# A later output projection and whole-width V in the all-chunk attention, and 64-row tiles in the path attention's block steps

### What is the reference?

```python
def _L0_xattn_ref(v, k, q, wq, bq, wk, bk, wv, bv, wo, bo):   # v = k = ctx, 16 heads of depth 8
    qh = _split_heads(q @ wq + bq, B)
    kh = _split_heads(k @ wk + bk, B)
    vh = _split_heads(v @ wv + bv, B)
    logits = jnp.einsum('bhqd,bhkd->bhqk', qh, kh) / jnp.sqrt(jnp.float32(DEPTH))
    weights = jax.nn.softmax(logits, axis=-1)
    attn = jnp.einsum('bhqk,bhkd->bhqd', weights, vh)
    concat = attn.transpose(0, 2, 1, 3).reshape(B, S, D_MODEL)
    return concat @ wo + bo
...
    # path attention: 16 heads, each with two directions; wh are unit directions, bh = beta
    Mw = jnp.where(strict, jnp.einsum('bhtd,bhsd->bhts', wh, wh) * bh[..., None], 0.0)
    rhs = jnp.where(strict, jnp.einsum('bhtd,bhjd->bhtj', wh, kh) * bh[..., None], 0.0)
    Bmat = jax.scipy.linalg.solve_triangular(Mw + jnp.eye(t, dtype=Mw.dtype), rhs, lower=True)
    qk = jnp.einsum('bhid,bhjd->bhij', qh, kh)
    qw = jnp.where(incl, jnp.einsum('bhid,bhtd->bhit', qh, wh), 0.0)
    logits = (qk - jnp.einsum('bhit,bhtj->bhij', qw, Bmat)) * SCALE
    logits = jnp.where(incl, logits, -1e+30)
    p = jax.nn.softmax(logits, axis=-1)
    o = jnp.einsum('bhij,bhjd->bhid', p, vh)
...
    x = _layernorm(x + _L0_xattn_ref(ctx_1024, ctx_1024, x, ...), axis=-1)
    x = _layernorm(x + _L1_attn_ref(x, ...), axis=-1)
```

### What does the change do?

In the all-chunk attention the output projection of the chunk before moves from the second pair to the third, the norm's sum of squares and root move to the first pair of the next chunk, its square to the fourth, its scaling to the second, and V's second half to the second pair. V is projected two batches at a time with 128 columns of weights, two matmuls for four. In the path attention a tile holds eight heads and not four (64 rows and columns), so a step has 32 matmuls for 64 and the block-diagonal copies have twice the elements. There, the outputs O and OT are kept in the space of E.

```diff
--- before.py
+++ after.py
@@ -36,7 +36,7 @@
 EPS = 1e-5
 LN_EXP_SET = 6
 BLK = 8
-HQ = 32 // DH
+HQ = 64 // DH
 
 
 def stage_semaphore(nc, g, name):
@@ -633,10 +633,9 @@
         pe.matmul(bank, self.w_qkvo[:, 1], self.C[:, u], start=True, stop=True).then_inc(self.k_ready, 1)
 
     def project_v(self, pe, bank, half, u):
-        for b in range(4):
-            at = (half * 4 + b) * S
-            mm = pe.matmul(bank[b % 2 * S:(b % 2 + 1) * S, b // 2 * P:(b // 2 + 1) * P], self.C[:, u, at:at + S],
-                           self.w_qkvo[:, 2], start=True, stop=True)
+        for pair in range(2):
+            at = (half * 2 + pair) * P
+            mm = pe.matmul(bank[:, pair * P:(pair + 1) * P], self.C[:, u, at:at + P], self.w_qkvo[:, 2], start=True, stop=True)
         mm.then_inc(self.v_ready[half], 1)
 
     def project(self, pe, centre, k_banks, out_bank, v_bank):
@@ -765,6 +764,7 @@
         block = ctx.enter_context(nc.Block())
         PAIRS = BC // 2
         LAST = chunk_count - 1
+        V_AT = 1 if LAST else 0
 
         def chunks(body):
             for n in range(chunk_count):
@@ -878,25 +878,28 @@
 
             def beside(pr, n, u):
                 if pr == 0:
-                    if norm.has(n - 2):
-                        pe.wait_ge(norm.logvar_ready, norm.count(n - 2))
-                    keys.project_v(pe, z0, 1, u)
+                    if inside(n, -1) and norm.has(n - 2):
+                        if n == 1:
+                            pe.wait_ge(v_copied[1], 4)
+                        norm.variance(pe, n - 2)
                     if inside(n, 1):
                         pe.wait_ge(k_copied, n + 2)
                         keys.project_q(pe, g, z1[:], n + 1)
+                if pr == V_AT:
+                    if inside(n, -1) and norm.has(n - 2):
+                        pe.wait_ge(norm.logvar_ready, norm.count(n - 2))
+                    keys.project_v(pe, z0, 1, u)
                 if pr == 1:
-                    if inside(n, -1):
-                        pe.wait_ge(v_copied[1], n * 4 + 4)
-                        project_o(n - 1)
                     if inside(n, 1):
                         pe.wait_ge(q_copied, 2 * n + 4)
                         keys.project_v(pe, z1, 0, 1 - u)
+                if pr == 2 and inside(n, -1):
+                    pe.wait_ge(v_copied[1], n * 4 + 4)
+                    project_o(n - 1)
                 if pr == 2 and inside(n, 2):
                     pe.wait_ge(v_copied[0], n * 4 + 8)
                     keys.project_k(pe, z1[:], n + 2, u)
-                if pr == 3 and norm.has(n - 1):
-                    if n == 0:
-                        pe.wait_ge(v_copied[1], 4)
+                if pr == 3 and n == LAST and inside(n, -1):
                     norm.variance(pe, n - 1)
                 if pr >= 2 and router and n == LAST:
 
@@ -964,21 +967,24 @@
 
             def beside(pr, n, u):
                 if pr == 0:
-                    keys.copy_v(act, z0, 1, n, u)
                     if inside(n, 1):
                         copy_q(n + 1, 1 - u)
                     if inside(n, -1):
                         copy_o(n - 1)
+                    if inside(n, -1) and norm.has(n - 2):
+                        norm.root(act, n - 2)
+                if pr == V_AT:
+                    keys.copy_v(act, z0, 1, n, u)
                 if pr == 1 and inside(n, 1):
                     keys.copy_v(act, z1, 0, n + 1, 1 - u)
-                if pr == 2 and norm.has(n - 1):
-                    norm.square(act, n - 1)
                 if pr == 2 and inside(n, 2):
                     if n:
                         act.wait_ge(k_spread[u], (loads(n, u) - (0 if u else 16)) * H)
                     keys.copy_k(act, z1[:], n + 2, u)
                 if pr == 3 and norm.has(n - 1):
-                    norm.root(act, n - 1)
+                    norm.square(act, n - 1)
+                    if n == LAST:
+                        norm.root(act, n - 1)
 
             def body(n, u):
                 for pr in range(PAIRS):
@@ -1044,12 +1050,11 @@
                     elif inside(n, 1):
                         shift(pr + 2 - PAIRS, n + 1)
                     scale(pr, n)
-                    if pr == 0:
-                        if inside(n, 1):
-                            keys.low_q(dve, Qbd[1 - u], z1, n + 1)
-                        if norm.has(n - 2):
-                            norm.scale(dve, n - 2)
-                    if pr == 1 and inside(n, -1):
+                    if pr == 0 and inside(n, 1):
+                        keys.low_q(dve, Qbd[1 - u], z1, n + 1)
+                    if pr == 1 and inside(n, -1) and norm.has(n - 2):
+                        norm.scale(dve, n - 2)
+                    if pr == 2 and inside(n, -1):
                         norm.add(dve, n - 1, bo[:, 0:1])
                     if pr == 2 and inside(n, 2):
                         keys.low_k(dve, z1[:], n + 2, u)
@@ -1904,7 +1909,7 @@
     LATER = NB - 1
     MQ = BC * LATER
     WIDE = NB * (S + BLK)
-    QUADS = P // 32
+    TILE = HQ * DH
     DV = DH + 1
     PAIRS = BC // 2
     SCALE = DH ** -0.5
@@ -1940,8 +1945,10 @@
         E = sb("E", [P, G, WIDE])
         top = sb("top", [P, 2, G])
         share = sb("share", [P, 2, BC, 2, S])
-        inv, O = sb("inv", [P, 2, 2 * H]), sb("O", [P, 2, 2, D])
-        OT = sb("OT", [P, 2, BC, S])
+        inv = sb("inv", [P, 2, 2 * H])
+        late = E[:].rearrange("p g x -> p (g x)")
+        O = late[:, 0:4 * D].rearrange("p (a r d) -> p a r d", a=2, r=2)
+        OT = late[:, 4 * D:4 * D + 2 * W].rearrange("p (r b s) -> p r b s", r=2, s=S)
         banks = ctx.enter_context(nc.psum_tensor(tag + "banks", [P, 8, W], F32))
 
         consts, low_ready, low_copied = sem("consts"), sem("low_ready"), sem("low_copied")
@@ -1977,7 +1984,7 @@
         by_block = TQ[:].rearrange("p (g n) c -> p g n c", n=LATER)
         rows = E[:, :, 0:NB * S].rearrange("p g (n j) -> p g n j", j=S)
         diagonal = E[:].rearrange("p g (n x) -> p g n x", x=S + BLK)[:, :, :, 0:BLK]
-        quads = [slice(32 * q, 32 * q + 32) for q in range(QUADS)]
+        tiles = [slice(at, at + TILE) for at in range(0, P, TILE)]
 
         def moved_part(r, t):
             columns = 2 * BLK - t
@@ -2112,11 +2119,11 @@
                         mm = pe.transpose(banks[:, 4 + half, b * P:(b + 1) * P], share[:, n % 2, half * 4 + b], ident[:])
                     mm.then_inc(pt_ready, 1)
 
-            def per_quad(out, bd, n, J):
+            def per_tile(out, bd, n, J):
 
                 for k in range(G):
                     r, b = divmod(k, BC)
-                    for at in quads:
+                    for at in tiles:
                         mm = pe.matmul(out[at, r, b * J:(b + 1) * J], bd[at, n % 2, k], state[at, r, b, 0:J], start=True, stop=True)
                 return mm
 
@@ -2143,13 +2150,13 @@
 
                     pe.wait_ge(k_moved, BLK - 1)
                     pe.wait_ge(abd_ready, n)
-                    per_quad(state_ps, Abd, n, J).then_inc(state_ready, 1)
+                    per_tile(state_ps, Abd, n, J).then_inc(state_ready, 1)
                     logits_inside(BLK - 1)
                 pe.wait_ge(qbd_ready, n)
-                per_quad(logits_ps, Qbd, n, J).then_inc(logits_ready, 1)
+                per_tile(logits_ps, Qbd, n, J).then_inc(logits_ready, 1)
                 if 1 < n < NB - 1:
                     pe.wait_ge(abd_ready, n)
-                    per_quad(state_ps, Abd, n, J).then_inc(state_ready, 1)
+                    per_tile(state_ps, Abd, n, J).then_inc(state_ready, 1)
                 if n == 1:
                     pe.wait_ge(inside_ready, 1)
                     coming.project(pe, g["centre"], (banks[:, 6],), banks[:, 7, 0:W // 2], banks[:, 7, W // 2:])
```

### What does the profiler show before the change?

The page is one execution under the profiler, slowest core; times in us unless marked ns, Lnnn a source line. Parts: engine busy times, 40 slices in busy tenths (PEclk is TensorE's granted clock), DMA queues, the critical chain, the costliest instruction groups (busy, mean ns, idle before and its releaser), DMA issues. The chain is left out here.

```text
span 681.4 us, 12981 instructions; the slowest of 8 cores (673.0 to 681.4 us)
## 1 busy us (share of the span) xinstructions
PE 582.3 (85%) x5393; PEld 410.9 (60%) x5393; DVE 405.3 (59%) x738; ACT 333.1 (49%) x563; POOL 188.3 (28%) x164
## 2 busy tenths in 40 slices
PE   5899999758889888989888698598776897898996
PEld 3677777436667666767555474265455683555885
DVE  1655555585767676674588854799856321424454
ACT  3466776725675666665343327200033414545664
POOL 1437767360001000000043424122331002442643
PEclk9999999968999999999989999799988878889999
DMA  8900000011211122100000006000000000200000
GB/s 223 292 3 2 0 1 0 1 25 30 48 29 35 35 46 47 22 12 1 1 0 1 1 1 186 1 0 1 1 4 4 4 3 5 78 1 1 0 1 16
DMA packets 22954, 19.83 MB, mean 29 GB/s; under 512 B 18224, under 2 KB 20016, under 8 KB 22000
## 3 DMA queue, kind: packets, MB, share of 16 engines
q1 hardware_dynamic: 22896, 19.00, 11.0%
HBM read 15.06 MB, written 0.26 MB: 22 GB/s over the span
## 5 line engine op out<-in xcount | busy, mean ns | idle before, releaser
L835 PE MATMUL s_s_ps<-s_Kbd,s_Qbd 128*128 128x512 f32 x216 | 65.0, 440 | 17.4 <-DVE s_E L1029 7.7
L963 ACT ACTIVATE s_E<-s_E 128x1024 f32<-128x1024 f32 x36 | 38.2, 1060 | 80.5 <-DVE s_E L1029 80.5
L1027 DVE TENSOR_REDUCE s_top<-s_s_ps 128x16 f32<-128x1024 f32 x36 | 44.0, 1222 | 36.7 <-PE s_s_ps L835 23.0
L1263 POOL TENSOR_TENSOR s_h<-s_u,s_a 128x512 f32<-128x512 f32 x16 | 20.2, 1278 | 163.4 <-ACT s_u L1232 163.4
L835 PEld LDWEIGHTS s_s_ps<-s_Kbd,s_Qbd 128*128 128x128 f32 x216 | 41.6, 207 | 29.8 <-issue 20.5
L862 PEld LDWEIGHTS s_o_ps<-s_Vbd,s_PT 128*64 128x64 f32 x1152 | 36.5, 138 | 17.2 <-ACT s_PT L990 14.1
L1029 DVE TENSOR_TENSOR s_E<-s_s_ps,s_top 128x1024 f32<-128x1024 f32 x36 | 44.1, 1224 | 1.2
L862 PE MATMUL s_o_ps<-s_Vbd,s_PT 128*64 128x18 f32 x1152 | 40.1, 212 | 2.5 <-ACT s_PT L990 2.3
L990 ACT COPY s_PT<-s_t_ps 128x512 f32<-128x512 f32 x72 | 38.3, 585 | 5.5 <-PE s_t_ps L849 5.3
L849 PE MATMUL s_t_ps<-ident,s_E 128*128 128x128 f32 x288 | 40.0, 283 | 0.0
L2240 ACT ACTIVATE s_share<-s_E 128x128 f32<-128x128 f32 (+7 forms) x8 | 5.5, 691 | 69.0 <-DVE s_E L2368 69.0
(11 more groups left out here) (471 smaller groups left out, 1480.6 us busy)
## 6 DMA issues: line engine op xcount, KB each, us to landing
s_Kbd<-s_K SPq DMA_DIRECT2D x112, 32.0 KB
s_C<-in_ctxT SPq DMA_DIRECT2D x9, 256.0 KB, 3.3
others<-in_xT SPq DMA_DIRECT2D x1, 1792.0 KB, 13.0
s_raw_experts<-in_s_gate SPq DMA_DIRECT2D x1, 1280.0 KB, 7.1
s_raw_experts<-in_s_up SPq DMA_DIRECT2D x1, 1280.0 KB, 10.8
s_raw_experts<-in_s_down SPq DMA_DIRECT2D x1, 1280.0 KB, 5.5
s_w_down<-in_s_down SPq DMA_DIRECT2D x1, 1024.0 KB, 11.8
s_raw_experts<-in_s_gate SPq DMA_DIRECT2D x1, 1024.0 KB, 13.6
```

The source lines that it names most:

```text
L835: mm = pe.matmul(s_ps[:, b], Qbd[u][:, q, at], Kbd[:, u, k, at], start=(q == 0), stop=(q == k == 1 and not masked))
L963: act.activation(E[:, pr % 2], E[:, pr % 2], ACT.Exp, scale=DH ** -0.5).then_inc(exp_ready, 1)
L1027: dve.tensor_reduce(top[:, e], s, AX_X, ALU.max).then_inc(top_ready, 1)
```

### How fast was the old version?

| | |
|---|---|
| median of 3 runs | 687.28 us (684.06 to 691.18) |
| profiled execution, its own time | 683.14 us |
| its span, slowest core | 681.4 us (cores 673.0 to 681.4) |
| TensorE busy | 582.3 us (85%), 5,393 matmul records |
| VectorE busy | 405.3 us (59%) |
| ScalarE busy | 333.1 us (49%) |
| GpSimd busy | 188.3 us (28%) |
| granted clock, slowest core | 0.946 |

### Faster or slower?

Run time went down by 1.1%.

The changed kernel takes 678.0 us (median of 20 runs, 674.4 to 687.9) against 687.8 us before (20 runs); the ratio is 0.989 with an interval of 0.985 to 0.993, so 7.6 us (5.0 to 10.1) are gone, a little under half of the 16 us that were forecast. (The comparison leaves disturbed runs out, so the ratio is not that of the two medians.)

A forecast was written before the change was run, and what follows sets the result against it. TensorE was taken to set the attention's pace, with instruction issue stopping the block steps. Terms -8 - 2 - 8 + 0.6 + 1.7 = -16 us took 687.3 to 671 us, range 661 to 681.

The forecast's parts named there:

- 8 us from the output projection's wait: All-chunk attention: projecting one pair later finds the copied attention output ready, removing 8 of 10.4 us of TensorE's waiting.
- 2 us from V in 128 columns: V's projection in the all-chunk attention: half the matmuls at double width save some 2 us over both banks.
- 8 us of issue idle in the block steps: Path attention's block steps: idle follows instruction count; 64-row tiles halve 1,664 records, removing 8 of 11.5 us.
- 0.6 us of busy time: Block steps: TensorE's matmul busy time goes from 22.4 to 23 us, between bounds of 15 and 29, adding 0.6 us.
- 1.7 us for the doubled copies: Block steps: doubled block-diagonal copies cost 0.7 us more for the first, awaited one and 1 us for the others.
- The strongest way to the other side: Block steps: no tile overlap +7, half the issue idle gone -6, copies +4; attention's wait returns; about 690 us, chance unstated.

### Why was the prediction wrong?

The time fell by 7.6 us of the 16 forecast. It fell because 64-row tiles took 6.9 us off the path attention's block steps (57.9 to 51.0 us, median of eight cores), and the new order 3.3 us off the all-chunk attention (193.6 to 190.3 us). With the tiles alone the steps took 51.6 us, and with the order alone the attention took 190.4. The 678.0 us lie inside the range of 661 to 681, but the move is less than half of the forecast one. The prediction failed above all in the attention, where it expected 10 us: the new order lengthened the stretch from the last chunk to the end of the stage by 3.9 us (26.9 to 30.8), and V's wider matmuls gave nothing. A slower clock right behind the block steps took another 1.5 us (17.2 to 18.7), and wasn't in the sum either.

**8 us from the output projection's wait: nearly the size for seven chunks, but not the mechanism, and the end was left out.** The forecast was that the projection, one pair later, finds its input ready, so that 8 of its 10.4 us of waiting go. That wait fell to 0.8 us, and the seven chunks ahead of the last gained 7.3 us. But the waiting came back elsewhere. Over chunks 2 to 5 of core 2 TensorE's waits (what waited, what ended it: us, times, longest) were before:

```profile
PE s_z L873 <- ACT s_OT L955: 6.5, 4, 1.6
```

and after:

```profile
PE s_z L638 <- ACT s_rstd L123: 2.9, 4, 0.7
PE s_s_ps L835 <- DVE s_E L1035: 1.6, 4, 0.4
PE s_o_ps L862 <- ACT s_PT L996: 1.4, 4, 0.4
```

6.5 us became 5.9. (L873 is the output projection, L638 V's, L835 the scores, L862 the weighing; L123 is the norm's logarithm on ScalarE.) The same four chunks by engine, before and (second fence) after; TensorE's busy time is the first after the length:

```profile
191.48:279.18 87.70, 80.59 (x852) 57.02 (x848) 60.84 (x85) 57.95 (x108) 1.88 (x2) 1.00 0.20 37
300.95:327.89 26.94, 25.47 (x242) 19.06 (x239) 10.95 (x21) 14.76 (x29) 0.00 (x0) 1.00 0.01 2
```

```profile
189.79:273.63 83.84, 77.91 (x820) 57.95 (x816) 61.61 (x85) 57.96 (x108) 1.89 (x2) 1.00 0.21 39
294.16:324.97 30.81, 27.07 (x240) 19.55 (x237) 11.68 (x21) 15.27 (x30) 0.00 (x0) 1.00 0.01 1
```

The four chunks went from 87.70 to 83.84 us, TensorE's busy time in them from 80.59 to 77.91, its idle time only from 7.1 to 5.9. With the order alone changed, the same four chunks took 84.15 us with 78.34 busy. So two thirds of the gain is recorded busy time of TensorE. The rows show a part of it: the projections of K, Q and the output took 592 ns a record for 630 to 645, some 1.1 us over their 24 records. Matmuls overlap and their ends are modelled, so the trace doesn't say more about where the rest went; that the gain came so near to the forecast 8 us is luck in part. That the logarithm in front of V's projection is not a single cost to be mended was shown by putting it ahead of Q's copies: its 4.5 us went, 7.6 us of waits for Q came, and the attention took 197.2 us.

**The last chunk wasn't in the sum.** Moving the norm back by a pair and more takes it out of one chunk and puts it into the next; at the end there is no next. The second rows of the fences above are the stretch from the last chunk's first transposes: TensorE busy 25.5 to 27.1 us, idle 1.5 to 3.7. What is in it after the change: one more variance (1.1 us), and these waits, where before only the output projection's (0.5) and the weighing's (0.6) of them stood:

```profile
PE s_z L114 <- ACT s_rstd L119: 1.3, 1, 1.3
PE s_o_ps L862 <- ACT s_PT L996: 0.8, 1, 0.8
PE s_z L873 <- ACT s_Vbd L667: 0.8, 1, 0.8
```

With the old order put back in the last chunk alone, that stretch was 28.8 us, while the chunk before it rose from 20.5 to 27.7 us: the cost sits where the delayed norm is caught up, and moves with it.

**2 us from V in 128 columns: none.** The forecast was that half as many matmuls, each twice as wide, take less time in all. The records are half as many (64 to 32 in one bank), and each counts for about twice as much busy time (83 and 175 ns), so that the sum stayed: 5.3 us before, 5.6 us after in that bank, 4.6 and 4.4 in the other. Without V's change the attention took 190.4 us, with it 190.3.

**8 us of issue idle in the block steps: all 11.5 went.** In the middle of groups of equal matmuls TensorE had stood for up to 2.4 us, which the forecast put down to the number of instructions; with 832 records for 1,664 it no longer did. The direction was right, the proportion was not: this idle time isn't spread over the instructions. The rows before the change, in the slowest core:

```profile
519.93 1.11 PE L2120 MATMUL s_banks<-s_K,s_Abd 32*32 32x32 f32 x107 [1.68 <-issue]
...
523.61 1.26 PE L2120 MATMUL s_banks<-s_K,s_Qbd 32*32 32x40 f32 x118 [0.52 <-issue]
...
527.06 2.22 PE L2120 MATMUL s_banks<-s_K,s_Abd 32*32 32x40 f32 x120 [2.10 <-issue]
```

Counted in TensorE's own stream of instructions (weights, matmuls and the waits between), these three stops are 256 instructions apart. The same holds for every stop of more than 0.25 us that the profile puts down to issue in the block steps, in all eight cores, before the change and with the order alone changed: they stand 256 instructions apart or a multiple of that, to within one instruction, and at the same places of the stream in every core. In all six kernels with 64-row tiles none of them is left. By an estimate from these records, 256 instructions are 128 of weights and 128 of matmul, and last 1.3 us at 10 ns a pair with 32-row tiles and 4.1 us at 32 ns with 64-row tiles. The profile's queue of instruction transfers (packets, MB, share of 16 engines) fits this; before:

```profile
q8 instruction: 43, 0.70, 0.4%
```

and after:

```profile
q8 instruction: 36, 0.59, 0.4%
```

Seven packets fewer for 1,808 instructions fewer in all. The Trainium skill, "Runtime: NRT & Kernel Launch", section "Instruction fetch mechanics", has each engine's instructions fetched in blocks of 256 while the current ones run, and calls the cost of crossing into a new block mostly hidden. The trace agrees with the block, by the packets (1,808 / 7 = 258) and by the distance between the stops. That the cost is mostly hidden holds here for 64-row tiles alone: with 32-row tiles a crossing cost up to 2.4 us. No run changed the fetching by itself, so the cause rests on where the stops stand.

**0.6 us of busy time: 6.2 us.** The forecast took 23 us for the steps' 64-row matmuls, between tiles that overlap by two (15) and not at all (29). Measured: 14.4 + 14.2 = 28.6 us, for 22.4 with 32-row tiles. A record of a 64-row tile takes 32 ns at 8 as at 56 columns, about what a full-height matmul with 64 columns of weights takes in the attention (35 ns). With 32-row tiles and the clock at 1.00, 126 records took 1.23 to 1.25 us at 16 and 32 columns, under 10 ns each, and 121 to 123 took 1.5 us at 48. The Trainium skill, "TensorEngine Tiling (Array Packing)", section "Key Properties", says that different tiles can load weights and multiply in parallel; the 32-row tiles' 10 ns fit that, and for two 64-row tiles on the diagonal these rows show no gain from it. Idle and busy together give -5.3 us of the -6.9. The clock is in the rest: the part of the steps at 1.2 GHz fell from 17.1 to 10.2 us, and TensorE's other matmuls there from 24.4 to 23.4 us (median of eight cores). It comes with the tiles, as with them alone it was 10.2 us too.

**1.7 us for the doubled copies: in the right size, by another way.** The forecast had the first of the block-diagonal copies cost 0.7 us more and the others 1 us. With the tiles alone the wait for the first copy rose from 3.1 to 3.6 us and a later one added 0.5; in the change the stretch ahead of the steps grew by 0.6 us. VectorE's spreading of K, with unchanged work, took 1.22 us eight times before. After, in the slowest core, six of the eight took 1.22 us and two took 2.97: both began while GpSimd was in the middle of one of its copies, which had doubled from 1.04 to 1.95 us. The other way round, GpSimd copies that began while VectorE spread K took up to 2.9 us. The Trainium skill, "SBUF — State Buffer", section "SBUF: two separate sides", says that VectorE with two inputs in SBUF and a GpSimd operation that reads SBUF hold a shared port pair by turns, each for its whole instruction; these times fit, though no run isolated it. One of the long spreadings stands ahead of the 0.5 us wait, with VectorE at work without a gap between them.

**The clock behind the steps wasn't in the sum.** Before, six of eight cores ran the weighing and the stage's end in 17.2 us at full clock, two in 20.3 and 21.7. After, four did, two took 20.3 and two 23.2 and 23.3. The slowest core of the profiled execution is one of the last two (stretches ahead of, in, and behind the fall; the clock is third from the end):

```profile
537.00:545.00 8.00, 6.96 (x128) 5.01 (x127) 2.39 (x4) 2.83 (x5) 0.00 (x0) 1.00 0.01 2
545.00:559.00 14.00, 14.00 (x174) 11.68 (x172) 2.77 (x7) 1.61 (x5) 0.00 (x0) 0.52 0.00 1
559.00:563.00 4.00, 4.00 (x20) 2.41 (x19) 0.98 (x3) 1.93 (x5) 0.00 (x0) 0.98 0.00 0
```

For some 13 us the clock is at 1.2 GHz, with TensorE busy all the while, and 6 us are lost on this core. The slowest core before had lost 4.5 us there (21.7), so between the slowest cores it costs 1.5 us, as it does in the median. With the tiles alone the median core took 23.2 us, with the order alone 17.2 in seven cores. Counted over the profiles, 3 of 16 cores fell there with 32-row tiles, and 30 of 40 with 64-row tiles: the fall comes with the tiles. Its trigger isn't settled. All these kernels fill TensorE's gaps in and behind the steps with 33 matmuls on constants, whose results nobody uses; taking these out of the changed kernel made the fall general (25.2 us in the median core), so it isn't that TensorE has too few gaps.

**The strongest way to the other side**, about 690 us, took 64-row tiles not side by side for +7 us, half of the issue idle staying, VectorE's doubled copies bounding the steps for +4, and the attention's wait returning in front of V's projection. The sum was wrong and two parts were right: 64-row tiles show no overlap (+6.2), and V's projection waits behind the logarithm. The idle put down to issue didn't stay, and the doubled copies made TensorE wait 1 us in the steps.

### What carries over to other kernels?

A step moved back in a software pipeline is worth its wait times the steady turns, less what the last turn must catch up: read the last turn's chain from the trace and put it into the sum (here +3.9 us against 7.3 gained). Where one engine's row of work is full, changing its order hands the wait to the next reader; look for who reads what now comes later. A small-tile matmul is to be priced by what its weights' columns cost in a measured row of equal width, and the number of instructions separately, by the idle time inside groups that wait for nothing: count how many instructions lie between two such stops, and how long the changed stream takes for as many.

### What did the runs show of the hardware that was not expected?

- Two 64-row, 64-column tiles on the diagonal, used in turn, show no overlap: 64 records in 2.04 to 2.07 us, for 8 to 56 columns alike; 32-row tiles took 1.23 us for 126 at 16 columns.
- The idle time inside groups of 32-row matmuls, up to 2.4 us at once, stood 256 instructions of TensorE's stream apart or a multiple of that, at the same places in all eight cores. Halving the matmuls removed all 11.5 us of it, not half.
- The granted clock fell to half for 13 us in the middle of full work, in some cores and not in others with the same program; without the 33 filling matmuls ahead it was low in all eight, and the weighing took 25.2 us for 17.2.
- VectorE's spreading of K took 2.97 us for 1.22 where it began inside a copy of GpSimd's, and GpSimd's copies that began inside a spreading took up to 2.9 us for 1.95.
- About 1 us less of VectorE's work per pair moved a steady chunk of four pairs by 0.8 us only.
